# Router logits as transposes added up on VectorE, and ranks by five shifted bf16 matmuls, in a graph attention and mixture-of-experts kernel

## The chip, the cores and the metric

One core of one Trainium2 chip runs the whole program. The time is the device time of one execution in microseconds (us). Three runs of the kernel before gave a median of 1537.94 us (1537.70 to 1538.48). The profile is one more execution of the same program, traced by the hardware profiler.

## The reference

The layer takes `x`, 32 graphs of 512 nodes with 256 features, and a 0/1 adjacency matrix `adj` of 512 x 512 per graph:

```
v, q, k = relu(layernorm(x) @ W + b)            # one W and b for each
att     = softmax(q k^T * adj - 9e15 * (1 - adj))
x       = x + relu((att v) @ Wo + bo)
tokens  = layernorm(x)                          # 16384 tokens of 256
logits  = tokens @ router_w.T                   # 8 experts
weights, experts = top-2 of softmax(logits), weights scaled to sum 1
out     = x + tokens + sum over the two experts of weight * (gelu(tokens @ w1 + b1) @ w2 + b2)
```

Everything is float32. The experts are routed sparsely: a token is computed by its two experts alone.

## The kernel before

The program has two stages. In the attention stage (about 1000 us) one graph after another is computed, and each token's row is scattered to DRAM, to a region for each of its two experts. A short table then tells which block of 256 rows belongs to which expert, and in the expert stage 135 such blocks are loaded, computed and added to the output by indirect DMAs.

Every fp32 product of weight is made of three matmuls of rounded halves (hi x hi, hi x lo, lo x hi; `split3`, L994). ScalarE (ACT) rounds the high halves, VectorE (DVE) subtracts them for the low ones.

Each engine has its own program, written out by hand in the order in which it runs, tied to the others by semaphores. The attention stage is a software pipeline: in the step of graph g (`graph(g)` on each engine), the router of graph g-1 runs, and the ranks, gates and slots of graph g-2. Steps 2 to 29 run in a loop of two graphs per turn, steps 0, 1, 30 and 31 are written out. What matters here, by engine:

- **TensorE (PE)**, `graph` at L1066: scores of the four row tiles (L1074, with `route_ranks(g - 2)` ahead of the third), values (L1085), transposes of the probabilities (L1094, which wait for all four exponentials), transposes of the next graph's normalised input (`xnT`, L1004), the product with the values, three of the four q/k projections of graph g+1, the router's input transposes (`route_in`, L1020), the fourth projection, `route_logitsT` (L1028, L1031), the first half of the output projection, `route_logits` (L1037), the second half.
- **DVE**, `graph` at L777: masks (L785) and row minima (L790) of the four score tiles, with the gate sums of graph g-2 (L696 to L711) between them; gate weights, places and slots (L715 to L735); the low halves of values, probabilities and next input (L624); the two layer norms' statistics (L628 to L638); the low halves of the rest; then the output rows of the first half (L864), `route_choose` (L663: copy the logits, top 8, shift, indices, two one-hot rows, `chosen_bf`), and the output rows of the second half. In eight steps DVE also splits an expert matrix (L880) between two graphs.
- **ACT**: normalisation (L491), the router's exponential (L573), the four exponentials of the probabilities (L538), rounding (L503, L533, L544, L549, L508), and `logitsT` from PSUM to SBUF (L569).
- **GpSimd (POOL)**, `graph` at L442: the indirect DMAs that scatter the rows of graph g-2 (L430, after DVE's slots L735), the roots of the layer norms by power (`root`, L398 and L400), the second norm's rows (L407), token numbers (L414, L416), the residual add (L422), and the mask's complement for the next graph (L391).

The router: `route_logitsT` leaves 16 rows of 512 tokens in PSUM, the products with the high (rows 0 to 7) and the low half (rows 8 to 15) of the router's weights. ACT copies them to `logitsT`. `route_logits` turns them into token rows of 8 logits. For the ranks, each of the four 128-token tiles needs, per expert, the tokens chosen ahead of it in its own tile (the triangular matrix `before`) and all those of the tiles ahead (`ones_bf`); the fifth group of 8 columns is the graph's total, added to `carry`.

Of the kernel before, what the change touches and what calls it, by code (L numbers as in the profile page):

```python
# [18 lines left out]
P = 128  # L19
F32 = mybir.dt.float32  # L20
F32R = mybir.dt.float32r
BF16 = mybir.dt.bfloat16
U32 = mybir.dt.uint32
I32 = mybir.dt.int32
ALU = mybir.AluOpType
ACT = mybir.ActivationFunctionType
AX = mybir.AxisListType
# [6 lines left out]
def build_program(nc, x, adj, wv, bv, wk, bk, wq, bq, wo, bo, router_w, w1, b1, w2, b2, out):  # L34
    G, N, D = x.shape
    E = router_w.shape[0]
    T = N // P
# [27 lines left out]
    with ExitStack() as whole:  # L65
        def sb(stack, name, shape, dt):
            return stack.enter_context(nc.sbuf_tensor(name, shape, dt))

        def sem(name):
            return whole.enter_context(nc.semaphore(name))  # L70

        bank = [whole.enter_context(nc.psum_tensor(f"bank{i}", [P, 512], F32)) for i in range(8)]
# [4 lines left out]
        ident = sb(whole, "ident", [P, P], F32)  # L77
        ones = sb(whole, "ones", [P, P], F32R)
        before = sb(whole, "before", [P, P], BF16)
        ones_bf = sb(whole, "ones_bf", [P, P], BF16)  # L80
# [26 lines left out]
        def wait_apart(eng, what, value):  # L107

            eng.wait_ge(what, value)  # L109
            eng.sem_inc(waited_apart, 1)  # L110


        with ExitStack() as ph:
# [5 lines left out]
            b2_scratch = sb(ph, "b2_scratch", [P, D], F32R)  # L119
            router_rows = sb(ph, "router_rows", [E, D], F32)  # L120
            router_t = sb(ph, "router_t", [P, C, 2 * E], F32R)
            fold = sb(ph, "fold", [2 * E, E], F32)
            minus_half = sb(ph, "minus_half", [P, T], F32)
            id_f = sb(ph, "id_f", [P, T], F32)
            BACK = 4
# [38 lines left out]
            logitsT = sb(ph, "logitsT", [2 * E, N], F32)  # L164
            logits = sb(ph, "logits", [P, T, E], F32)
# [1 line left out]
            top8_at = sb(ph, "top8_at", [P, T, 8], U32)  # L167
            top2_at = sb(ph, "top2_at", [P, T, 2], F32)
            is_top = sb(ph, "is_top", [P, 2, T, E], F32)
            chosen_bf = sb(ph, "chosen_bf", [P, T, E], BF16)  # L170
            shifted = sb(ph, "shifted", [P, T, E], F32)
            expo = sb(ph, "expo", [P, T, E], F32)
            gate_sum = sb(ph, "gate_sum", [P, 4, T], F32)
            gates = sb(ph, "gates", [P, T, E], F32)
# [73 lines left out]
            chosen_ready = sem("chosen_ready")  # L248
# [9 lines left out]
            def rows_of(q, pair):  # L258

                return 16 * 2 * T * pair + (16 * (E + 7) if q == 1 else 0)  # L260

            route_step = sem("route_step")
# [346 lines left out]
            def vector_attention(dve):  # L609
# [50 lines left out]
                def wide(ap):  # L660
                    return ap.to_broadcast([P, T, E])

                def route_choose(g):  # L663

                    step = [0]

                    def then(i):
                        step[0] += 1
                        i.then_inc(route_step, 1)
                        dve.wait_ge(route_step, ROUTE * g + step[0])  # L670

                    dve.wait_ge(logits_psum, g + 1)
                    step[0] += 1
                    dve.tensor_copy(logits[:].rearrange("p t e -> p (t e)"), bank[3][:, 0:T * E]).then_inc(route_step, 1)
                    wait_apart(dve, route_step, ROUTE * g + step[0])
                    for t in range(T):
                        i = dve.max(top8[:, t, :], logits[:, t, :])
                    then(i)
                    dve.tensor_tensor(shifted[:], logits[:], wide(top8[:, :, 0:1]), ALU.subtract).then_inc(expo_in, 1)
                    for t in range(T):  # L680
                        i = dve.max_index(top8_at[:, t, :], top8[:, t, :], logits[:, t, :])
                    then(i)
                    then(dve.tensor_copy(top2_at[:], top8_at[:, :, 0:2]))
                    for k in range(2):
                        i = dve.tensor_tensor(is_top[:, k], expert_no[:].unsqueeze(1).to_broadcast([P, T, E]),
                                              wide(top2_at[:, :, k:k + 1]), ALU.is_equal)
                    then(i)
                    dve.tensor_tensor(chosen_bf[:], is_top[:, 0], is_top[:, 1], ALU.add).then_inc(chosen_ready, 1)
                    assert step[0] == CHOOSE


# [1 line left out]
                def gate_sums(g):  # L693
                    dve.wait_ge(expo_ready, g + 1)
                    dve.wait_ge(chosen_ready, g + 1)
                    dve.tensor_reduce(gate_sum[:, 0, :], expo[:], AX.X, ALU.add)  # L696
                    dve.tensor_tensor(gates[:], expo[:], chosen_bf[:], ALU.mult).then_inc(route_step, 1)

                def chosen_sum(g):
                    dve.wait_ge(route_step, ROUTE * g + CHOOSE + 1)  # L700
# [36 lines left out]
                def finish_routing(g, q):  # L737
                    gate_sums(g)
                    chosen_sum(g)
                    guard_sum(g)  # L740
                    invert_sum(g)
                    weights_and_ranks(g, q)
                    places(g)
                    places_top(g)
                    slots_out(g, q)
# [10 lines left out]
                dve.wait_ge(router_psum, 1)  # L756
                router_f = bank[7][:, 0:C * E].rearrange("p (c e) -> p c e", c=C)
                dve.tensor_copy(router_t[:, :, 0:E], router_f).then_inc(router_hi_made, 1)
                dve.tensor_tensor(fold[:], ident[0:2 * E, 0:E], ident[0:2 * E, E:2 * E], ALU.add)
                biases = bank[7][:, C * E:C * E + C * (E + 2)].rearrange("p (c e) -> p e c", c=C)  # L760
                dve.tensor_copy(b1_all[:], biases[:, 0:E, :])
                dve.wait_ge(router_hi_made, 1)
# [14 lines left out]
                def graph(g, q, first=False, last=False, load_after=True):  # L777
# [19 lines left out]
                    if late:  # L797
                        gate_sums(g - 2)
# [47 lines left out]
                    if not first and not last:  # L846
                        route_choose(g - 1)
# [52 lines left out]
                for i in range(2):  # L900
                    residual(G - 1, 1, i)
                stats2(G - 1, 1)
                route_choose(G - 2)

                def experts(some):
# [7 lines left out]
                for c in range(C):  # L913
                    route_in(G - 1, c)
                experts(range(EARLY_MATS + 2, EARLY_MATS + 4))
                route_choose(G - 1)
                finish_routing(G - 1, 1)

# [63 lines left out]
                for q in range(2):  # L982
                    i = dve.tensor_scalar(landed[:, q], bank[4][0:1, H * P:H * P + FIRST_LOADS], float(rows_of(q, G // 2) - rows_of(q, MIDDLE // 2)),
                                          float(rows_of(q, MIDDLE // 2)), ALU.mult, ALU.add)
# [6 lines left out]
            def tensor_attention(pe):  # L991
# [42 lines left out]
                def route_logits(g):  # L1034
                    wait_apart(pe, logitsT_ready, g + 1)
                    for t in range(T):
                        i = pe.matmul(bank[3][:, t * E:(t + 1) * E], logitsT[:, t * P:(t + 1) * P], fold[:], start=True, stop=True)  # L1037
                    i.then_inc(logits_psum, 1)

                def route_ranks(g):  # L1040

                    pe.wait_ge(chosen_ready, g + 1)
                    for t in range(T + 1):
                        dst = bank[2][:, t * E:(t + 1) * E]
                        if t < T:
                            i = pe.matmul(dst, before[:], chosen_bf[:, t, :], start=True, stop=(t == 0))
                        for s in range(t):
                            i = pe.matmul(dst, ones_bf[:], chosen_bf[:, s, :], start=(t == T and s == 0), stop=(s == t - 1))
                    i.then_inc(rank_psum, 1)

                xnT(0)
# [3 lines left out]
                for c in range(C):  # L1055
                    at = C * E + c * (E + 2)
                    i = pe.transpose(bank[7][:, at:at + E + 2], b_rows[:, c * P:(c + 1) * P], ident[0:E + 2, 0:E + 2])
# [8 lines left out]
                def graph(g, q, first=False, last=False):  # L1066
# [43 lines left out]
                    if last:  # L1110

                        for i2 in range(2):
                            project(g, i2)
                        route_in(g - 1, q)
                        route_logitsT(g - 1)
                        route_logits(g - 1)
                        return
# [10 lines left out]
                    if not first:  # L1128
                        route_logits(g - 1)
# [25 lines left out]
                route_in(G - 1, 1)  # L1155
                route_logitsT(G - 1)
                route_logits(G - 1)
                route_ranks(G - 1)

                pe.wait_ge(rows_found, 1)  # L1160
                for n, found in enumerate((block_row, not_early)):
                    for h in range(H):
                        at = (n * H + h) * P
                        i = pe.transpose(bank[4][0:1, at:at + P], found[:, h:h + 1], ident[:])
                i.then_inc(rows_turned, 1)
                pe.wait_ge(experts_found, 1)
                for n, found in enumerate((block_e, block_clash)):
                    for h in range(H):
                        at = (n * H + h) * P
                        i = pe.transpose(bank[5][0:1, at:at + P], found[:, h:h + 1], ident[:])  # L1170
# [304 lines left out]
        with nc.Block() as block:  # L1475

            @block.sync
            def _(sp):
                sync_attention(sp)
                sync_experts(sp)  # L1480

            @block.gpsimd
            def _(pool):
                gpsimd_attention(pool)
                gpsimd_experts(pool)

            @block.scalar
            def _(act):
                scalar_attention(act)
                scalar_experts(act)  # L1490

            @block.vector
            def _(dve):
                vector_attention(dve)
                vector_experts(dve)

            @block.tensor
            def _(pe):
                tensor_attention(pe)
                tensor_experts(pe)  # L1500
# [23 lines left out]
```

## Time and profile before

| | before |
|---|---|
| median of 3 runs | 1537.94 us (1537.70 to 1538.48) |
| the profiled execution | 1539.31 us |
| its span, first to last instruction | 1537.6 us |
| mean granted TensorE clock | 0.979 |
| PE busy | 1439.2 us (94%) |
| weight loads (PEld) busy | 1284.5 us (84%) |
| DVE busy | 1216.8 us (79%) |
| ACT busy | 929.3 us (60%) |
| POOL busy | 989.1 us (64%) |

The span is the time between the first and the last instruction that the profiler recorded; 1.7 us of the execution lie outside. Busy is the time in which an engine executes; matmuls are pipelined, so PE's busy time counts overlapping parts once. A share is an average over both stages: which wait ends last is seen only in the timelines. In a timeline each line has the start and the time of one instruction, or of several of the same kind in a row (x8). A bracket at its end tells how long the engine was idle ahead of it and whose result ended that.

### The profile page before, as it was taken

What the parts mean: (1) busy time and instruction counts of PE and PEld (TensorE: products, weight loads), DVE (VectorE), ACT (ScalarE), POOL (GpSimd) and SP (SyncE); (2) the same over time, 40 slices, a digit from 0 to 9 for tenths busy, and PEclk for the clock granted to TensorE, in tenths of its full rate; (3) what the DMA queues carried; (4) which work ended last, traced back from release to release, by engine and by line L of the source; (5) the groups of instructions that cost most, each with busy time, mean ns of one, the idle gap of its engine ahead of it and who ended that gap; (6) DMA issues with size and microseconds to landing.
All of it is one profiled execution on the core that took longest, in us unless ns stands there. A gap on an engine that the chain in (4) does not pass through costs nothing. (4 is left out here: it accounts for less than half of the span.)

```text
span 1537.6 us, 38265 instructions
## 1 busy us (share of the span) xinstructions
PE 1439.2 (94%) x9886; PEld 1284.5 (84%) x9887; DVE 1216.8 (79%) x3738; ACT 929.3 (60%) x1939; POOL 989.1 (64%) x951
## 2 busy tenths in 40 slices
PE   5999999999999999999999999499999999999992
PEld 4888888888888888888888888389999999999992
DVE  5789989988988898888888888767766767777661
ACT  4555565655656565555555655367777777777771
POOL 4254665566456546646655654748888888888886
PEclk9999999999999999999999999689999999999996
DMA  8434333433333343343334333278888888898875
GB/s 267 160 113 141 123 112 124 144 112 119 126 137 108 126 140 112 126 137 127 112 132 142 112 115 104 83 166 149 148 144 144 144 141 141 145 147 146 141 112 63
DMA packets 146291, 203.09 MB, mean 132 GB/s; under 512 B 14326, under 2 KB 103306, under 8 KB 146250
## 3 DMA queue, kind: packets, MB, share of 16 engines
q0 software_dynamic: 52560, 75.73, 28.4%
q1 hardware_dynamic: 93508, 126.77, 25.8%
q8 instruction: 15, 0.25, 0.1%
q14 instruction: 24, 0.20, 0.0%
q10 hardware_dynamic: 184, 0.15, 0.0%
HBM read 110.12 MB, written 92.48 MB: 132 GB/s over the span
## 5 line engine op out<-in xcount | busy, mean ns | idle before, releaser
L430 POOL DMA_INDIRECT rows_dram<-rows,slot x256 | 255.4, 998 | 355.7 <-DVE slot L735 277.4
L1271 POOL DMA_INDIRECT out_rows<-y,token x270 | 422.3, 1564 | 87.5 <-issue 44.0
L1408 PE MATMUL bank<-xT_hi,now 128*128 128x256 f32 x540 | 164.3, 304 | 0.0
L538 ACT ACTIVATE prob<-prob,neg_max 128x512 f32<-128x512 f32 x128 | 92.1, 720 | 102.4 <-DVE neg_max L790 102.4
L1408 PE MATMUL bank<-w_hi,h_hi 128*128 x540 | 153.0, 283 | 0.0
L1410 PE MATMUL bank<-xT_hi,now 128*128 128x256 f32 x540 | 152.9, 283 | 0.0
L1409 PE MATMUL bank<-xT_lo,now 128*128 128x256 f32 x540 | 152.5, 282 | 0.0
L1410 PE MATMUL bank<-w_hi,h_lo 128*128 x540 | 152.4, 282 | 0.0
L1409 PE MATMUL bank<-w_lo,h_hi 128*128 x540 | 152.4, 282 | 0.0
L491 ACT ACTIVATE xn<-x_norm,norm_bias,rstd 128x256 f32<-128x256 f32 x128 | 66.6, 591 | 117.4 <-POOL norm_bias L400 117.4
L1366 DVE COPY token<-xrow 128x2 uint32<-128x2 uint32 x135 | 31.7, 235 | 127.3 <-DMA out_rows<-y,token 123.9
L624 DVE TENSOR_TENSOR qk_lo<-bank,qk_hi 128x512 fp32r<-128x512 f32 x128 | 88.1, 688 | 54.9 <-ACT bank L509 54.7
L1312 ACT ACTIVATE h_hi<-bank,b_all 128x256 fp32r<-128x256 f32 x270 | 113.3, 471 | 26.9 <-PE bank L1410 16.9
L1296 ACT CAST xT_hi<-bank 128x512 fp32r<-128x512 f32 x135 | 79.2, 587 | 80.9 <-PE bank L1424 79.0
L1357 DVE TENSOR_SCALAR y<-bank,gate 128x256 f32<-128x256 f32 x270 | 117.0, 475 | 2.3 <-PE bank L1410 2.3
L508 ACT ACTIVATE qk_hi<-bank,bias_qk 128x512 fp32r<-128x512 f32 x128 | 89.3, 698 | 35.8 <-PE bank L998 31.6
L1312 ACT ACTIVATE bank<-bank,b_all 128x256 f32<-128x256 f32 x270 | 109.7, 452 | 0.0
L549 ACT CAST oT_hi<-bank 128x512 fp32r<-128x512 f32 x64 | 37.5, 586 | 116.8 <-PE bank L998 113.2
L1302 ACT CAST now<-w_hi 128x512 fp32r x135 | 83.8, 621 | 39.3 <-issue 25.0
L996 PE MATMUL bank<-qk_hi 128*128 128x512 f32 x256 | 103.6, 405 | 2.1 <-DVE qk_lo L624 2.1
L996 PE MATMUL bank<-w_hi,v_hi 128*128 128x512 f32 x256 | 103.6, 405 | 0.9 <-DVE w_hi L624 0.9
L1376 DVE TENSOR_TENSOR h_lo<-bank,h_hi 128x512 fp32r<-128x512 f32 x135 | 92.6, 686 | 14.7 <-ACT bank L1312 13.5
(217 smaller groups left out, 4949.2 us busy)
## 6 DMA issues: line engine op xcount, KB each, us to landing
xrow<-rows_dram SPq DMA_DIRECT2D x135, 272.0 KB, 3.4
adj_t<-in_adj SPq DMA_DIRECT2D x32, 1024.0 KB, 5.4
x_norm<-in_x SPq DMA_DIRECT2D x32, 512.0 KB, 3.5
x_res<-in_x SPq DMA_DIRECT2D x32, 512.0 KB, 4.0
out_rows<-x SPq DMA_DIRECT2D x32, 512.0 KB, 2.9
out_rows<-y,token POOLq DMA_INDIRECT x270
w_lo<-in_L_ffn_w SPq DMA_DIRECT2D x16, 256.0 KB, 6.4
rows_dram<-rows,slot POOLq DMA_INDIRECT x256, 2.5
```

The source lines that it names most:

```text
L430: pool.indirect_dma_start(rows_dram, bass.IndirectOffsetOnAxis(ap=slot[:, q, k, t:t + 1], axis=0), rows[:, q, t, :], None).then_inc(scatte ...
L508: act.activation(qk_hi[:, u, :], bank[4 + u][:], ACT.Relu, bias=bias).then_inc(qk_hi_ready, 1)
L538: act.activation(prob[:, t, :], prob[:, t, :], ACT.Exp, bias=neg_max[:, t:t + 1], scale=-1.0, accum_out=row_sum[:, t:t + 1]).then_inc(prob ...
L624: return dve.tensor_tensor(dst, src, hi.bitcast(F32), ALU.subtract)
L996: pe.matmul(dst, a_hi, b_hi, start=start, stop=False)
L1271: pool.indirect_dma_start(out, bass.IndirectOffsetOnAxis(ap=token[:, s, t:t + 1], axis=0), y[:, s, t, :], None, compute_op=ALU.add).then_i ...
L1312: i = act.activation(h_hi[:, s % HSLOTS, c, :] if half else full, full, ACT.Gelu, bias=b1_all[:, bass.ds(e, 1), c:c + 1].rearrange("p o c ...
L1357: i = dve.tensor_scalar(y[:, s, t, :], bank[4 + s % YBANKS][:, t * D:(t + 1) * D], gate[:, s, t:t + 1], None, ALU.mult)
L1376: dve.tensor_tensor(both(h_lo[:, s % HSLOTS]), bank[2 + s % 2][:], both(h_hi[:, s % HSLOTS]).bitcast(F32), ALU.subtract).then_inc(h_lo_don ...
L1408: pe.matmul(dst, a_hi, b_hi, start=start, stop=False)
L1409: pe.matmul(dst, a_hi, b_lo, start=False, stop=False)
L1410: return pe.matmul(dst, a_lo, b_hi, start=False, stop=stop)
```

## The change

Two functions of TensorE's program change, and what goes with them on DVE.

`route_logits`: each of the four 16 x 128 pieces of `logitsT` was multiplied by `fold`, a 16 x 8 matrix of two stacked identities, which turned it and added the two halves in one fp32 matmul. Now each is transposed to 128 x 16, and DVE adds the halves: `logits` is no longer a copy of 32 columns from PSUM but a sum over two, read in a strided order. `fold` goes, and with it one DVE instruction at the start.

`route_ranks`: 4 + 10 bf16 matmuls of 8 columns each become one of 40 columns with `before` and four with `ones_bf`, of 32, 24, 16 and 8 columns, each shifted by one tile against its target. `chosen_bf` gets a fifth group of zeros (set once at the start), so that the total falls out as a fifth tile.

```
-            fold = sb(ph, "fold", [2 * E, E], F32)
-            chosen_bf = sb(ph, "chosen_bf", [P, T, E], BF16)
+            chosen_bf = sb(ph, "chosen_bf", [P, T + 1, E], BF16)
...
-                    dve.tensor_copy(logits[:].rearrange("p t e -> p (t e)"), bank[3][:, 0:T * E]).then_inc(route_step, 1)
+                    dve.tensor_reduce(logits[:], bank[3][:, 0:T * 2 * E].rearrange("p (t h e) -> p t e h", t=T, h=2),
+                                      AX.X, ALU.add).then_inc(route_step, 1)
...
-                dve.tensor_tensor(fold[:], ident[0:2 * E, 0:E], ident[0:2 * E, E:2 * E], ALU.add)
+                dve.memset(chosen_bf[:, T], 0.0)
...
                     for t in range(T):
-                        i = pe.matmul(bank[3][:, t * E:(t + 1) * E], logitsT[:, t * P:(t + 1) * P], fold[:], start=True, stop=True)
+                        i = pe.transpose(bank[3][:, t * 2 * E:(t + 1) * 2 * E], logitsT[:, t * P:(t + 1) * P],
+                                         ident[0:2 * E, 0:2 * E])
                     i.then_inc(logits_psum, 1)
...
-                    for t in range(T + 1):
-                        dst = bank[2][:, t * E:(t + 1) * E]
-                        if t < T:
-                            i = pe.matmul(dst, before[:], chosen_bf[:, t, :], start=True, stop=(t == 0))
-                        for s in range(t):
-                            i = pe.matmul(dst, ones_bf[:], chosen_bf[:, s, :], start=(t == T and s == 0), stop=(s == t - 1))
+                    chosen = chosen_bf[:].rearrange("p t e -> p (t e)")
+                    pe.matmul(bank[2][:, 0:(T + 1) * E], before[:], chosen, start=True, stop=False)
+                    for s in range(1, T + 1):
+                        i = pe.matmul(bank[2][:, s * E:(T + 1) * E], ones_bf[:], chosen[:, 0:(T + 1 - s) * E], start=False, stop=(s == T))
                     i.then_inc(rank_psum, 1)
```

## Rows read from the trace of the kernel before

**Rows 1.** List of waits: waiter, line, releaser, us in total, times, longest

```profile
PEld bank L1094 <- ACT prob L538: 20.8, 29, 1.7
```

**Rows 2.** Timeline of PE, probability transposes: start us, us, engine, line, operation

```profile
121.58 1.97 PE L1094 MATMUL bank<-ident,prob 128*128 128x128 f32 x16 [1.53 <-ACT prob L538]
...
511.83 1.97 PE L1094 MATMUL bank<-ident,prob 128*128 128x128 f32 x16
...
542.52 1.97 PE L1094 MATMUL bank<-ident,prob 128*128 128x128 f32 x16 [1.44 <-ACT prob L538]
```

**Rows 3.** Timeline of ACT, the graph whose transposes start at 511.83

```profile
503.85 2.08 ACT L491 ACTIVATE xn<-x_norm,norm_bias,rstd 128x256 f32<-128x256 f32 x4 [4.21 <-POOL norm_bias L400]
...
511.59 0.19 ACT L538 ACTIVATION_READ_ACCUMULATOR prob<-prob,neg_max 128x1 f32 x1
```

**Rows 4.** Timeline of DVE, the same graph and the next router step

```profile
506.08 0.19 DVE L696 TENSOR_REDUCE gate_sum<-expo 128x4 f32<-128x32 f32 x1 [0.85 <-ACT expo L573]
...
513.76 0.16 DVE L735 CAST slot<-slot_f 128x8 uint32<-128x8 f32 x1
...
519.60 0.17 DVE L638 TENSOR_SCALAR var_eps<-mv 128x4 f32<-128x4 f32 x1
...
530.24 0.19 DVE L674 COPY logits<-bank 128x32 f32<-128x32 f32 x1
...
530.99 0.82 DVE L679 TENSOR_TENSOR shifted<-logits,top 128x32 f32<-128x32 f32 x1
```

**Rows 5.** Timeline of POOL, the same stretch

```profile
519.95 1.04 POOL L398 TENSOR_TENSOR rstd<-var_eps,minus_half 128x4 f32<-128x4 f32 x1 [0.33 <-DVE var_eps L638]
...
529.37 2.39 POOL L422 TENSOR_TENSOR x<-x,rows 128x1024 f32<-128x1024 f32 x1
```

**Rows 6.** Timeline of PE, logits block, scores and ranks, each with what follows

```profile
499.88 1.05 PE L1037 MATMUL bank<-fold,logitsT 16*128 16x8 f32 x8
500.86 0.39 PE L996 MATMUL bank<-wo_hi,oT_hi 128*128 128x256 f32 x1
...
502.39 0.40 PE L996 MATMUL bank<-qk_hi 128*128 128x512 f32 x1
...
505.14 0.20 PE L1046 MATMUL bank<-chosen_bf,before 128*128 128x8 bf16 x2
...
505.51 0.48 PE L996 MATMUL bank<-qk_hi 128*128 128x512 f32 x1
```

**Rows 7.** Timeline of PE, the four small transposes of the start

```profile
12.35 0.38 PE L1054 MATMUL bank<-ident,router_rows 8*128 8x8 f32 x2
12.58 0.36 PE L1057 MATMUL bank<-ident,y_sb 10*128 10x10 f32 x2
```

**Rows 8.** Groups of DVE by line and shape: count | busy us, mean ns | idle before

```profile
L731 DVE TENSOR_REDUCE slot_f<-place_top 128x8 f32<-128x64 f32 x32 | 6.7, 208 | 0.1
```

**Rows 9.** Timeline of DVE, masks of the second and third score tile of graph 2

```profile
84.72 0.69 DVE L785 SCALAR_TENSOR_TENSOR prob<-bank,adj_t 128x512 f32<-128x512 f32 x1 [0.48 <-PE bank L998]
...
86.55 0.69 DVE L785 SCALAR_TENSOR_TENSOR prob<-bank,adj_t 128x512 f32<-128x512 f32 x1 [0.36 <-PE bank L998]
```

**Rows 10.** Last graph's logits: stretch with PE and PEld busy, granted clock, DMA share; DVE's timeline

```profile
984.30:986.30 2.00, 1.84 (x8) 1.77 (x8) 0.50 0.28 87
...
986.26 0.19 DVE L674 COPY logits<-bank 128x32 f32<-128x32 f32 x1 [2.65 <-PE bank L1037]
```

**Rows 11.** Timeline of PE, scores of the first graph

```profile
26.33 0.47 PE L996 MATMUL bank<-qk_hi 128*128 128x512 f32 x1 [2.14 <-DVE qk_lo L624]
...
28.16 0.63 PE L997 MATMUL bank<-qk_lo,qk_hi 128*128 128x512 f32 x1
...
31.43 0.40 PE L996 MATMUL bank<-qk_hi 128*128 128x512 f32 x1
```

**Rows 12.** Timelines of ACT and DVE, the next graph's input after its transposes

```profile
514.27 0.58 ACT L503 CAST xnT_hi<-bank 128x512 fp32r<-128x512 f32 x1 [0.56 <-PE bank L1004]
...
515.03 0.68 DVE L624 TENSOR_TENSOR xnT_lo<-bank,xnT_hi 128x512 fp32r<-128x512 f32 x1
```

More of the change, by code:

```diff
@@ L687, in route_choose @@
                     then(i)
-                    dve.tensor_tensor(chosen_bf[:], is_top[:, 0], is_top[:, 1], ALU.add).then_inc(chosen_ready, 1)
+                    dve.tensor_tensor(chosen_bf[:, 0:T], is_top[:, 0], is_top[:, 1], ALU.add).then_inc(chosen_ready, 1)
                     assert step[0] == CHOOSE
@@ L696, in gate_sums @@
                     dve.tensor_reduce(gate_sum[:, 0, :], expo[:], AX.X, ALU.add)
-                    dve.tensor_tensor(gates[:], expo[:], chosen_bf[:], ALU.mult).then_inc(route_step, 1)
+                    dve.tensor_tensor(gates[:], expo[:], chosen_bf[:, 0:T], ALU.mult).then_inc(route_step, 1)
                 def chosen_sum(g):
```

## The prediction

> **What bounds the kernel now.** I read the page first: PE is busy 94% of the span, DVE 79%, so PE looks like the bound, and PE time saved like time won. The list of waits says otherwise for the attention stage: PE's weight load for the probability transposes (L1094) waits for ACT's exponential in 29 graphs, 20.8 us in all [rows 1]. The timelines of one pair of graphs show why. The last exponential's row sum is read out until 511.59 + 0.19 = 511.78 and PE's transposes start at 511.83 [rows 2, 3]; the same 0.05 us stands between the two in each of the 29. In nine of them the profile counts 1.28 to 1.53 us of idle PE ahead of the transposes (the first is 121.58 with 1.53, the last 542.52 with 1.44); eight of these are the graphs ahead of which DVE also splits an expert matrix, one follows a late POOL [rows 2].
>
> So I follow the exponentials back. DVE starts the routing sums of the older graph (L696) at 506.08 after 0.85 us of waiting for ACT's `expo`; ACT got to it late because its normalisation (L491) waited 4.21 us for POOL's `norm_bias` [rows 3, 4]. POOL waits for no other engine from the root at 519.95 to that `norm_bias`'s successor, and the root waits for DVE's `var_eps` (519.60 + 0.17) [rows 4, 5]. From 506.08 to there DVE has no idle time. DVE sums, DVE statistics, POOL, ACT, DVE sums: a ring of 29.3 us in which no PE instruction of the changed lines stands. A second tie inside it: DVE's `shifted` (L679) takes 0.82 us instead of 0.19 because it ends with POOL's residual add, 529.37 + 2.39 = 531.76 against 530.99 + 0.82 = 531.81 [rows 4, 5]; so it does in 29 of 32 graphs.
>
> **The change part by part.** *Logits to rows.* Now eight records, from 499.88 to the next matmul's start at 500.86: 0.98 us a graph, 0.1225 each [rows 6]. A transpose leaves one record where the fp32 matmul leaves two: the two router and two bias transposes of the start, of 8 and 10 rows, took 12.35 to 12.58 + 0.36 = 12.94, 0.59 us for four, started 0.115 apart, with TensorE at its lower level [rows 7]. Four of them in place of eight records: I take half of 0.98, a gain of 0.49 (bounds: 0, if a transpose costs as much as both records; 0.75, if they start twice as close at full level).
>
> *Ranks.* Fourteen bf16 matmuls take 505.14 to 505.51, 0.37 us, 0.026 each [rows 6]. Five of 40, 32, 24, 16 and 8 columns: 0.13 at that pace, a gain of 0.24 (bounds 0.1, at twice that pace, and 0.3). PE thus has 0.73 us less to do per graph, all of it ahead of the transposes that wait for the exponentials anyway. The wait grows by 0.73 and the ring doesn't shorten: 0 in the graphs from the fourth on. What hides it is the ring; without it the change would be worth 0.73 in each.
>
> *Reduction for copy.* The copy (530.24) takes 0.19 us [rows 4]. Of a reduction of 64 elements the trace has L731, 208 ns [rows 8]; the output here is four times as wide. Bounds -0.01 to +0.06, taken +0.03. In the loop it lies under L679's wait for POOL, which has 0.6 us to give, and the copy starts about 0.1 us earlier with its logits: 0. Not hidden in the last two graphs: +0.03 each. The memset for `fold`: one small DVE instruction for another, 0.
>
> *Would POOL hold the reduction too?* L679 reads two SBUF tiles and is held; the copy, which reads PSUM alone, runs in 0.19 in the same stretch [rows 4, 5]. No reduction stands there, so the cost is between 0 and 0.74 us a graph; I take 0, by the copy, which has the same source. The Trainium skill ("SBUF — State Buffer", section "Who interferes with whom") says that on trn2 `tensor_reduce` never contends for the port shared with GpSimd, which would make the rival on it below impossible; no row here shows that for this operand.
>
> *Graph 2.* Only here is DVE still behind PE: it waits 0.48 and 0.36 us for scores [rows 9]. Logits 0.49 and ranks 0.24 earlier move its masks, exponentials and slots by 0.73, and POOL's ring starts that much earlier: -0.73, once (bounds 0 and -0.84).
>
> *The last graph.* The chain is serial there. Its logits take 1.84 us with the clock at 0.50, and DVE waits 2.65 us for them [rows 10]. With four transposes at the pace of the start, 0.59: -1.25 (bounds -0.85, from 1.84 halved and a little for the pipeline's end, and -1.4). With the two reductions -1.2. The ranks lie under DVE's gate sums. Table, first row loads and experts follow on this chain.
>
> *The wait that the change lengthens.* Nine PE waits go from 1.28 - 1.53 to 2.0 - 2.3 us. The trace has one of that size within matmul work: 2.14 us before 26.33. What followed: the eight 512-column matmuls from 28.16 to 31.43 took 3.27 us, 0.41 each, TensorE's 1.2 GHz level; twelve of the same shape from 502.39 to 505.14 took 2.75, 0.23 each [rows 6, 11]. At that pace eight take 1.84: 1.4 us lost. The waits of 1.28 to 1.53 were not followed by this: the 16 transposes behind them take 1.97 us, as behind the short wait at 511.83 [rows 2]. After the longer waits PE has the probability and `xnT` transposes before it, and these stand close before the ring: ACT's `xnT_hi` waits 0.56 us for PE, ends at 514.85, and DVE's `xnT_lo` needs it at 515.03, on its way to `var_eps` [rows 12]. 0.18 of a delay is hidden, the rest moves `var_eps`, the root and all behind. Price of a fall: between 0 (it comes after the transposes) and 1.4 - 0.18 = 1.2; taken 1.2, because all 24 transposes follow in the next 3 us. How many of nine: 2.2 is close to the wait that fell and well above 1.53, the longest that stayed. I take five (bounds 0 and 9): +6.0.
>
> The Trainium skill ("TensorE: Matmul & The Clock Gate", section "HAM oscillation — how this bites in real kernels") tells of a kernel, with longer waits than these, that fell at every tile, since every tile had the same wait. By that all nine fall, +10.8, and the time would be 1546.8; the trace has shown one fall in one such wait.
>
> *Sum.* -0.73 - 1.2 + 6.0 = +4.1 us. Against its own execution, 1539.31 us with 1537.6 of span and 1.7 around it: 1543.4. That execution lies 1.4 above the median of the runs shown, so against 1537.94: 1542.0.
>
> **The rivals.** *The clock holds* at 2.2 us: for it, nine waits up to 1.53 behind which it held, with the same dense work around them; against it, 26.33. The sum is then -1.9: 1536.0, no change. It decides if fewer than two graphs fall.
>
> *PE is the bound after all*, in 30 graphs 0.73 us each, -22: 1514.8 with the tail. For it only the busy share; against it, that PE's transposes follow the exponentials by 0.05 us in 29 graphs.
>
> *POOL holds the reduction* until 531.76. L677 and L679 follow it, 0.74 us later. In the graphs without an expert split the 0.85 us of waiting before L696 covers it; in the eight with one it doesn't: +5.9 - 1.9 = +4.0, 1541.9 with the clock up, 1547.9 with it down.
>
> **How the numbers follow.** The forecast (some graphs fall) 0.66, 1542.0, its own range 1538 to 1546 (three to eight falls of 0.7 to 1.2 us, less 1.9); clock holds 0.25, 1535 to 1537.5; PE bound 0.04; reduction held 0.05. What this kernel's measurement can tell from no change is about 0.2%, 3.1 us: slower means above 1541.0. Of the forecast's 0.66 two thirds lie there, 0.44, and 0.49 with the held reduction; 0.45 within (a third of the forecast, nearly all of the second case); 0.06 faster (PE bound, and a little of the second case). Range over the cases 1535.0 to 1546.5.
>
> **What would show it.** Right: L1094's waits grow by some 0.7 us in every graph, the period of 58.6 us for a pair of graphs without experts stays, and between 110 and 550 us there are stretches in which 512-column matmuls or transposes start about twice as far apart, each followed by a late `var_eps` and root. The logits block is 0.5 us shorter, the ranks' 0.24. L679 still ends with POOL's add. The last logits take about 0.6 us instead of 1.84. Wrong: granted clock and spacing unchanged behind the nine waits (then 1536), PE's waits before L1094 unchanged and the period shorter (then PE was the bound), a reduction of 0.9 us (then POOL holds it).

## The result, and the profile after

The changed kernel takes 1545.64 us in the median of five runs (1539.70 to 1547.03), the kernel before beside it 1538.48 (1537.70 to 1539.07): a ratio of 1.0039, 95% interval 1.0025 to 1.0054. It is slower, by 0.4%, although TensorE has 23 us less to do (PE busy 1415.9 us instead of 1439.2). The profiled execution took 1545.64 us with a span of 1543.9, 6.3 more than before.

Where the lines of the kernel after are named, those behind the removed `fold` are one lower than before: the probability transposes of L1094 are L1093, `var_eps` L637, the logits L673; some in between are the same. First the group of the probability transposes in the list of the costliest groups (count, busy us, mean ns, idle before and its releaser), then the weight loads' wait in the list of waits:

```profile
L1093 PE MATMUL bank<-ident,prob 128*128 128x128 f32 x512 | 72.3, 302 | 41.2 <-ACT prob L537 41.2
```

```profile
PEld bank L1093 <- ACT prob L537: 47.1, 29, 2.6
```

The wait that was 20.8 us in 29 graphs [rows 1] is now 47.1 in the same 29, 0.91 more in each. What PE saves it spends here, as long as the same exponential releases it. The timeline of PE after shows three of these transposes: an ordinary graph, and two ahead of which DVE has split an expert matrix.

```profile
148.83 1.97 PE L1093 MATMUL bank<-ident,prob 128*128 128x128 f32 x16 [0.96 <-ACT prob L537]
...
179.52 3.57 PE L1093 MATMUL bank<-ident,prob 128*128 128x128 f32 x16 [2.41 <-ACT prob L537]
182.93 1.04 PE L1004 MATMUL bank<-ident,xn 128*128 128x128 f32 x8
...
487.98 1.97 PE L1093 MATMUL bank<-ident,prob 128*128 128x128 f32 x16 [2.34 <-ACT prob L537]
```

Behind 0.96 us of waiting, 16 transposes take 1.97 us. Behind 2.41 the same 16 take 3.57. Behind 2.34, in the third line, they take 1.97 again. The windows say what differs (start and end, length, PE busy, granted clock, DMA share, GB/s):

```profile
148.50:152.50 4.00, 3.67 (x28) 1.00 0.94 343
180.00:184.00 4.00, 4.00 (x24) 0.64 0.90 332
487.50:491.50 4.00, 3.52 (x27) 1.00 0.92 324
```

A mean of 0.64 over these four microseconds is TensorE's 1.2 GHz level for most of them, 2.4 GHz for the rest. Note that PE looks fullest, 4.00 of 4.00, where it does least, 24 matmuls. Such slow transposes follow six of the eight waits of 2.34 to 2.44 us, those that begin at 179.52, 240.99, 302.42, 363.87, 425.32 and 547.95; not the ones at 119.53 and 487.98, and not the ninth long wait of before, which is now 1.56. I call each of the six a fall.

What a fall costs is read on DVE, in the same two graphs, and on ACT ahead of it. ACT, rounding of the next graph's first transposed input:

```profile
151.27 0.58 ACT L502 CAST xnT_hi<-bank 128x512 fp32r<-128x512 f32 x1 [0.57 <-PE bank L1004]
...
183.57 0.59 ACT L502 CAST xnT_hi<-bank 128x512 fp32r<-128x512 f32 x1 [1.45 <-PE bank L1004]
```

DVE, its low half and the end of the statistics:

```profile
156.60 0.17 DVE L637 TENSOR_SCALAR var_eps<-mv 128x4 f32<-128x4 f32 x1
...
184.19 0.69 DVE L623 TENSOR_TENSOR xnT_lo<-bank,xnT_hi 128x512 fp32r<-128x512 f32 x1 [1.35 <-ACT xnT_hi L502]
...
188.77 0.16 DVE L637 TENSOR_SCALAR var_eps<-mv 128x4 f32<-128x4 f32 x1
```

ACT's wait of 0.56 us for PE [rows 12] is 1.45, and `xnT_lo`, which followed its predecessor at once, waits 1.35. `var_eps` starts 156.60 - 148.83 = 7.77 us behind the probability transposes in the graph without a fall and 188.77 - 179.52 = 9.25 behind them in the graph with one: 1.48 later. The next graph's transposes start at 210.28, 30.76 us after 179.52. In the kernel before, the same two graphs' transposes stand on these lines:

```profile
181.55 1.97 PE L1094 MATMUL bank<-ident,prob 128*128 128x128 f32 x16 [1.46 <-ACT prob L538]
...
210.82 1.97 PE L1094 MATMUL bank<-ident,prob 128*128 128x128 f32 x16
```

They are 29.27 us apart, so the kernel after takes 1.49 more here, the same within 0.01: the ring hands the whole delay on.

The two edits themselves. PE, the logits block and the ranks, with what follows each:

```profile
166.11 0.42 PE L1037 MATMUL bank<-ident,logitsT 16*128 16x16 f32 x4
166.46 0.39 PE L996 MATMUL bank<-wo_hi,oT_hi 128*128 128x256 f32 x1
...
170.71 0.19 PE L1045 MATMUL bank<-chosen_bf,before 128*128 128x40 bf16 x1
170.75 0.24 PE L1047 MATMUL bank<-chosen_bf,ones_bf 128*128 128x32 bf16 x4
170.85 0.47 PE L996 MATMUL bank<-qk_hi 128*128 128x512 f32 x1
```

Four transposes hold PE for 166.46 - 166.11 = 0.35 us instead of 0.98, five rank matmuls for 0.14 instead of 0.37 [rows 6]. The reduction is in DVE's groups by shape, and in one timeline with `shifted` and POOL's residual add (the last line is POOL's):

```profile
L673 DVE TENSOR_REDUCE logits<-bank 128x32 f32<-128x64 f32 x32 | 6.9, 216 | 1.4 <-PE bank L1037 1.4
```

```profile
626.73 0.21 DVE L673 TENSOR_REDUCE logits<-bank 128x32 f32<-128x64 f32 x1
...
627.51 0.86 DVE L679 TENSOR_TENSOR shifted<-logits,top 128x32 f32<-128x32 f32 x1
```

```profile
625.93 2.40 POOL L421 TENSOR_TENSOR x<-x,rows 128x1024 f32<-128x1024 f32 x1
```

The reduction runs in 0.21 us in the middle of POOL's add (625.93 to 628.33), while `shifted` is held to that add's end (627.51 + 0.86 = 628.37), as before [rows 4, 5]. The last graph, PE and DVE:

```profile
991.56 0.57 PE L1037 MATMUL bank<-ident,logitsT 16*128 16x16 f32 x4 [0.76 <-ACT logitsT L568]
```

```profile
992.17 0.23 DVE L673 TENSOR_REDUCE logits<-bank 128x32 f32<-128x64 f32 x1 [1.38 <-PE bank L1037]
```

Its block takes 0.57 us instead of 1.84, and DVE waits 1.38 for it instead of 2.65 [rows 10], 1.27 less. The difference of the spans, by the starts of the probability transposes graph by graph:

| | forecast | profile after less before, us |
|---|---|---|
| up to the first graph's transposes (35.82, before 36.84) | 0 | -1.0 |
| graph 2 (period 27.87, before 28.82) | -0.73 | -0.95 |
| falls | 5 x 1.2 = +6.0 | 6 x 1.48 = +8.9 |
| other graphs, some 0.01 each | 0 | +0.4 |
| last transposes to the end (581.9, before 582.9) | -1.2 | -1.0 |
| sum | +4.1 | +6.3 |

The first line is no effect of the change: the same transposes start at 36.05 us and at 37.46 in the profiles of two kernels below whose start is that of the kernel after.

### The profile page after: what moved, and what is told of

It is laid out like the page before. It is cut to its first block and busy times, and to the rows that moved or that the text cites. A ratio compares the mean times of both kernels' runs of the same rounds, so it can differ in the third digit from the quotient of the medians.

```text
span 1543.9 us, 37433 instructions
## 1 busy us (share of the span) xinstructions
PE 1415.9 (92%) x9470; PEld 1261.6 (82%) x9471; DVE 1220.8 (79%) x3738; ACT 930.5 (60%) x1939; POOL 989.7 (64%) x951
## 5 line engine op out<-in xcount | busy, mean ns | idle before, releaser
L1093 PE MATMUL bank<-ident,prob 128*128 128x128 f32 x512 | 72.3, 302 | 41.2 <-ACT prob L537 41.2
```

## The experiments

Theory 1: PE's saved time goes into its wait for the exponentials, the clock falls behind the longer waits, and that is all that makes the kernel slower; without it the change is worth 2 us. Rivals: one of the edits costs time by itself (the reduction, the ranks), or the falls come from PE's new instructions and not from the wait.

**Unused work in the wait.** The kernel after, with four matmuls that nobody reads ahead of the wait:

```
+                    if not early(g):
+                        for _ in range(4):
+                            pe.matmul(bank[3][:], ones[:], qk_hi[:, C, :], start=True, stop=True)
                     pe.wait_ge(prob_ready, 4 * g + 4)
```

> The changed kernel with four 512-column matmuls (0.92 us, into a free PSUM bank, their result unused) put between the values and the wait for the exponentials, from the third graph on. Theory 1 (the lengthened wait lets TensorE's clock fall, and the ring pays): PE's idle time before the transposes goes back from 2.4 to about 1.5 us in the nine graphs, no fall, no 30.7 us period in the even graphs; what is left is the early gain of graph 2 and the shorter last logits, about 1.9 us: 1536.5 us (1535.5 to 1538). Theory 2 (the reduction or the transposes cost the time wherever they stand): 1545 us or more, since PE work is only added.

1537.26 us (1536.11 to 1539.05), ratio to before 0.9989 (0.998 to 0.9998). The timeline of PE where the kernel after fell:

```profile
177.75 1.09 PE L1092 MATMUL bank<-qk_hi,ones 128*128 128x512 f32 x4
180.18 1.97 PE L1096 MATMUL bank<-ident,prob 128*128 128x128 f32 x16 [1.34 <-ACT prob L537]
181.98 1.04 PE L1004 MATMUL bank<-ident,xn 128*128 128x128 f32 x8
```

The transposes take 1.97 us in all 29 graphs and the granted clock from 110 to 560 us is 1.00 (0.98 in the kernel after). The kernel does more and is faster, by 8 us against the kernel after. The edits are all still there, so none of them costs what was lost.

**Two instead of four.**

> The changed kernel with two unused 512-column matmuls ahead of the wait instead of four: the waits of the expert graphs go from 2.34 - 2.44 to about 1.9, between 1.7 (ranks alone, no fall) and 2.17 (logits alone, six falls). Theory 1 says only that the falls are fewer than six: 0 to 4, 1537 to 1544. Rival (it is the amount of PE work in the graph, not the wait's length): as with four, none or as without, six.

1543.10 us (1540.37 to 1548.35), ratio 1.0021 (1.0007 to 1.0036). The profiled execution, one of the slower at 1546.87, has six falls behind eight waits of 1.89 to 2.03 us, more than the 0 to 4 expected. One of the six began late: behind the transposes' start at 120.19 the granted clock is 1.00 up to 121.5 us and 0.50 from 121.6 to 125.0, and the next transposes come about 0.8 us late, half of a full fall's price. The PE timeline has the same wait with and without one:

```profile
180.87 1.97 PE L1096 MATMUL bank<-ident,prob 128*128 128x128 f32 x16 [1.89 <-ACT prob L537]
...
240.89 3.56 PE L1096 MATMUL bank<-ident,prob 128*128 128x128 f32 x16 [1.95 <-ACT prob L537]
```

The time lies between those with none and four. Six falls is the number that the rival expected: above 1.9 us a longer wait didn't bring more of them in the profiles here, and one wait's length doesn't say whether it will be followed by one. That the amount of PE's work decides, as the rival has it, is ruled out by the split's move below: there PE has as little to do as in the kernel after, the waits are short, and nothing falls.

**Less work in another place.** The kernel before without the lo x hi third of the values' products (its values are less exact): PE has about 0.9 us less to do ahead of the transposes, in matmuls that the change doesn't touch.

```
-                                i = split3(dst, xnT_hi[:, c, t * P:(t + 1) * P], xnT_lo[:, c, t * P:(t + 1) * P],
-                                           w_hi["v"][:, c, :], w_lo["v"][:, c, :], False, c == C - 1)
+                                pe.matmul(dst, xnT_hi[:, c, t * P:(t + 1) * P], w_hi["v"][:, c, :], start=False, stop=False)
+                                i = pe.matmul(dst, xnT_hi[:, c, t * P:(t + 1) * P], w_lo["v"][:, c, :], start=False, stop=(c == C - 1))
```

> The kernel before, with its own logits and ranks, that leaves out the low-by-high matmul of the values (8 of 28 matmuls a graph, 0.94 us of PE work ahead of the same wait). Theory 1: the wait grows from 1.44 to about 2.4 us, the clock falls behind it in four to seven of the nine graphs at 1.5 us each, and the kernel gets slower by doing less: 1543 to 1548 us. Theory 2: nothing of the change is in it, 1537.5 to 1538.5 us.

1549.24 us (1547.87 to 1550.49), ratio 1.0068 (1.0053 to 1.0084): slower by doing less, a little more than expected. The waits of the eight split graphs are 2.37 to 2.45 and six falls are back, two of which began late, as here:

```profile
180.93 2.47 PE L1094 MATMUL bank<-ident,prob 128*128 128x128 f32 x16 [2.39 <-ACT prob L538]
183.18 1.92 PE L1004 MATMUL bank<-ident,xn 128*128 128x128 f32 x8
```

The granted clock is 1.00 from 180.95 to 182.20 us and 0.50 from 182.30 to 185.60, so most of this fall lies on the transposes of the next input. Transposes of logits, shifted ranks and the reduction are all absent here: none of them is needed for a fall.

**Half of the change.** The logits' half alone (the fourteen rank matmuls of before put back):

```
-                    chosen = chosen_bf[:].rearrange("p t e -> p (t e)")
-                    pe.matmul(bank[2][:, 0:(T + 1) * E], before[:], chosen, start=True, stop=False)
...
+                    for t in range(T + 1):
+                        dst = bank[2][:, t * E:(t + 1) * E]
+                        if t < T:
+                            i = pe.matmul(dst, before[:], chosen_bf[:, t, :], start=True, stop=(t == 0))
...
```

> The changed logits (transposes and reduction) with the fourteen rank matmuls of before. Theory 1: the wait is 1.44 + 0.65 = 2.1 us, as long as the one that was followed by a fall at the start: two to six falls, less 1.7 of gain, 1539.5 to 1546 us. Theory 2 with the cost in the logits: 1545 us in each run; with the cost in the ranks: 1537 us.

1544.55 us (1543.68 to 1547.35), ratio 1.0041 (1.0026 to 1.0057). The waits are 2.17 to 2.26 us; six falls follow the eight, one of which began late.

The ranks' half alone, first version: the fp32 matmul by `fold` and the copy are back, and at the start DVE makes both `fold` and the zero tile, one instruction more than in either kernel.

```
+                dve.tensor_tensor(fold[:], ident[0:2 * E, 0:E], ident[0:2 * E, E:2 * E], ALU.add)
                 dve.memset(chosen_bf[:, T], 0.0)
```

> The five shifted rank matmuls with the logits of before (fp32 matmul with the folding matrix, copy). Theory 1: the wait is 1.44 + 0.23 = 1.7 us, between the longest after which the clock held (1.53) and the shortest after which it fell (2.14): no fall or one or two, 1537.5 to 1541 us. Theory 2 with the cost in the logits: 1538.2 us; with the cost in the ranks: 1545 us.

1591.88 us (1589.23 to 1592.26), ratio 1.0338. No theory had 53 us. DVE's first masks (the group of its mask line: busy, mean, idle before and releasers) show it:

```profile
L786 DVE SCALAR_TENSOR_TENSOR prob<-bank,adj_t 128x512 f32<-128x512 f32 x128 | 87.8, 686 | 49.5 <-issue 45.9 <-PE bank L999 3.1
```

DVE stood idle for 45.9 us with nothing to wait for that the profile shows; in the kernel after the same group has 3.3 us idle in all. The time lies in seven gaps of 6.2 to 6.8 us ahead of the first mask of every second graph from the fifth on. DVE's loop with the expert splits has eight turns, so there are seven jumps back to its start. The second version leaves the zero tile to POOL, so that DVE runs as many instructions as before:

```
+                    pool.memset(chosen_bf[:, T], 0.0)
...
-                dve.memset(chosen_bf[:, T], 0.0)
+                dve.tensor_tensor(fold[:], ident[0:2 * E, 0:E], ident[0:2 * E, E:2 * E], ALU.add)
```

> The five shifted rank matmuls alone; the fp32 matmul by `fold` and the copy stay. The zero tile is set by POOL, so that DVE runs as many instructions as in the kernel before (the first version of this experiment had one more). PE does 0.23 us less a graph, so the waits of 1.44 to 1.53 us grow to 1.65 to 1.8. Theory 1 (a wait of that length is seldom or never followed by half rate; only those above 2 us are): 0 to 2 falls of 1.5 us, 1537.5 to 1541. Rival (any longer wait than 1.53 falls): 1543 to 1547 with six falls. Rival (the 53 us of the first version came from the rank matmuls): about 1590 again; then the extra DVE instruction had no part in it.

1539.64 us (1538.22 to 1541.40), ratio 0.9999 (0.9989 to 1.0008). The waits are 1.63 to 1.70 us, and none is followed by a fall. The ranks alone change nothing that can be measured; it takes the logits' 0.63 us to bring the waits to where the clock falls.

**One instruction more.** The kernel before with a memset on DVE of a tile that nobody reads, ahead of its two loops, or between them:

```
                 dve.tensor_tensor(fold[:], ident[0:2 * E, 0:E], ident[0:2 * E, E:2 * E], ALU.add)
+                dve.memset(one_more[:], 0.0)
```

> The kernel before with one more DVE instruction at the start (a memset of a tile that nothing reads, 0.1 us, ahead of the two loops). Theory A (in the first version of the ranks experiment DVE stood still in the first loop because its code lay one instruction further on, and part of it was fetched again in every turn): some 50 us slower, about 1590, with DVE idle by issue in graphs 4 to 17 and some 59 packets of instructions on that queue instead of 24. Theory B (it was something of the rank matmuls together with the fold): 1538 to 1541, 24 packets.

> The same memset between DVE's two loops, so that the first loop lies where it lay. Theory A: the first loop runs as before, the second is shifted by one instruction; 1538 to 1541 if only the first loop's place matters, or slower in graphs 18 to 29 alone (5 to 6 us a turn of two graphs, up to 36 us) if the second loop is hit. Theory B: 1538 to 1541.

Ahead: 1592.62 us in the median of two runs, ratio 1.0344 (1.0314 to 1.0374). Between: 1539.47, ratio 0.9996 (0.9985 to 1.0007). With the instruction ahead of the loops, DVE's timeline has the gap at the start of a turn, and the instructions' queue of the DMAs (packets, MB, share) has more than twice its traffic:

```profile
150.25 0.69 DVE L787 SCALAR_TENSOR_TENSOR prob<-bank,adj_t 128x512 f32<-128x512 f32 x1 [6.58 <-issue]
```

```profile
q14 instruction: 60, 0.48, 0.1%
```

In the kernels before and after, and with the instruction between the loops, that queue has 24 packets and 0.20 MB. Between 140 and 560 us, where the seven standstills lie, it moves 34 packets with the instruction ahead of the loops, four of them from 143 to 151 us, around the first standstill; in the kernel before, and with the instruction between the loops, it moves none there. So what DVE stands still for is instructions, brought in anew at each jump back, because the first loop begins one instruction later. The standstills add up to 7 x 6.5 = 46 us, part of which stands where DVE waited anyway: by the starts of their probability transposes, the seven graphs with a standstill are 39.7 us longer than in the kernel before, and the seven behind them 12.7. The latter goes with the slow transposes that follow PE's waits of 5.4 to 7 us (3.67 us for the 16 behind the first), but wasn't taken apart further. No expert split stands ahead of these seven waits and the clock falls at every one, so a fall doesn't need the split ahead of it. The Trainium skill ("Advanced Engine Details and Errata", section "ISA Cache") says that an engine's instruction cache has two lines of 256 instructions. From that one can argue that a loop that reaches into a third is fetched in every turn; the packets agree with it, but no run here shows the lines themselves. The kernel after swaps one DVE instruction for one, and so is spared.

**The reduction alone.** The fp32 matmul keeps its cost but multiplies by a 16 x 16 identity, and DVE adds the halves:

```
-                        i = pe.matmul(bank[3][:, t * E:(t + 1) * E], logitsT[:, t * P:(t + 1) * P], fold[:], start=True, stop=True)
+                        i = pe.matmul(bank[3][:, t * 2 * E:(t + 1) * 2 * E], logitsT[:, t * P:(t + 1) * P], ident[0:2 * E, 0:2 * E], start=True, stop=True)
```

> The kernel before with the reduction alone: the fp32 matmul takes a 16 x 16 identity instead of `fold`, so that PE does what it did, and DVE adds the halves. Theory 1 (the reduction is 0.025 us longer than the copy and lies under the wait for POOL's residual add; PE's wait stays below 1.6 us): 1538.0 to 1540.0, no fall in the loop. Rival (the reduction, by its strided read or by POOL, is what made the kernel slower): 1543 to 1546, with waits unchanged and no falls.

1540.52 us (1538.26 to 1543.77) beside 1539.88 for the kernel before, ratio 1.0005 (0.9995 to 1.0014); waits of 1.43 to 1.52 in the split graphs, and no fall. The median is 0.5 us above the expected range, but the kernel before stands 1.4 us above its first runs there. The reduction costs nothing that can be measured.

**The wait itself taken away.** In eight graphs the wait is long because DVE's expert split stands at the head of the graph's masks. Here it is moved to later in the same graph, behind three of the four low halves of the next graph's queries and keys (the expectation below speaks of seven of eight, but a graph has four):

```
                     graph(2 * i, 1)
-                    expert_lo(i - 1)
...
-                    graph(2 * i + 1, 0)
+                    graph(2 * i + 1, 0, split=i)
...
+                            if split is not None and u == 2 * C - 1:
+                                expert_lo(split - 1)
                             qk(g + 1, u)
```

In the kernel after:

> The changed kernel with DVE's expert split moved from between two graphs to later in the second one, behind seven of its eight q/k projections' low halves, out of the stretch that the exponentials wait for. Theory 1 (the split is why PE waits 1.4 us longer in eight graphs; without that, the wait is about 1.0 in all graphs and nothing falls): periods of 29.3 us in all graphs, no granted clock of 0.5 between 110 and 550 us, and 8 x 1.41 + 6 x 1.48 us less: 1524 to 1527. Rival (the split is on DVE's path wherever it stands, the ring is DVE's own work): the period stays 30.7, waits above 2 us somewhere else, 1537 to 1546.

And in the kernel before:

> The kernel before with the same move of the split. Theory 1: 8 x 1.41 us less, 1526 to 1528.5, with waits of 0.2 to 0.3 us. The changed kernel with the move should then be 1 to 3 us faster than this one: the change's own worth (graph 2 and the last graph) once no clock falls. Rival (what the change costs has another cause than the clock behind the long waits): the changed kernel with the move is 5 to 8 us slower than this one, as without the move.

After with the move: 1528.51 us (1526.78 to 1529.34), ratio 0.9923 (0.991 to 0.9937). Before with the move: 1530.41 (1529.16 to 1531.27), ratio 0.9935 (0.9922 to 0.9949). PE's timeline in the kernel after with the move, two graphs in a row that had 30.69 and 29.27 us in the kernel before:

```profile
178.72 1.97 PE L1095 MATMUL bank<-ident,prob 128*128 128x128 f32 x16 [1.08 <-ACT prob L537]
...
208.21 1.97 PE L1095 MATMUL bank<-ident,prob 128*128 128x128 f32 x16 [1.15 <-ACT prob L537]
```

No wait is above 1.6 us, nothing falls, the granted clock from 110 to 560 us is 1.00, and the change made in this kernel is 1.9 us faster than the kernel without it, where without the move it was 6 slower by the ratio. The medians lie 1.5 and 1.9 us above what was expected. The kernel before stands 1.4 above its first runs there; besides, a pair of graphs takes 29.37 + 29.45 = 58.82 us in the kernel before with the move, 1.15 less than the 59.97 with the split in front and not 1.41, so part of the split still stands in the ring. The kernel after with the move is the fastest of all; beside the kernel before with the move, its slowest run (1529.34) lies 0.2 us above the other's fastest.

| kernel | waits of the eight split graphs, us | falls in its profile | ratio to before |
|---|---|---|---|
| before | 1.43 to 1.53 | 0 | 1 |
| reduction alone | 1.43 to 1.52 | 0 | 1.0005 |
| ranks alone | 1.63 to 1.70 | 0 | 0.9999 |
| after, two fillers | 1.89 to 2.03 | 6, one late | 1.0021 |
| logits alone | 2.17 to 2.26 | 6, one late | 1.0041 |
| after | 2.34 to 2.44 | 6 | 1.0039 |
| before, less work in the values | 2.37 to 2.45 | 6, two late | 1.0068 |
| after, four fillers | 1.34 to 1.56 | 0 | 0.9989 |
| after, split moved | 1.04 to 1.13 | 0 | 0.9923 |

## Why the forecast came out as it did

The mechanism was the one forecast: slower, by clock falls behind some of the lengthened waits, with the change's own gains behind them. Several of its sizes were off: +4.1 us was forecast, and it was +6.3 in the profiles and +7.2 in the medians. The 1545.64 us lie at the upper edge of the forecast's own range, 1538 to 1546. That the trace of the kernel before held a fall to read a price from was luck: the wait of 2.14 to 2.15 us ahead of the first graph's scores [rows 11] stands in all thirteen profiles here, and in five of them the granted clock stays at 1.00 behind it.

- **What bounds the kernel: held.** The transposes follow the exponentials by 0.05 us in the same 29 graphs, and the ring's period of an undisturbed pair stays at 58.6 to 58.7 us. The rival "PE is the bound" is out: 23 us less on PE, and no graph behind graph 2 is shorter.
- **Logits block: under-sized.** Forecast 0.49 us of gain by the start's transposes at the lower clock [rows 7]; it was 0.98 - 0.35 = 0.63. I had kept 0.75 as a bound for the full clock, and the truth lies between. That those transposes ran at the lower level isn't in the granted clock, of which the trace has no record before 21 us; it shows in the eight input transposes just ahead of them, 1.94 us where the loop's take 1.04. **Ranks:** 0.24 forecast, 0.23 measured.
- **Graph 2:** -0.73 forecast, -0.95 measured. DVE's two waits for scores [rows 9] are gone. Most of the difference is the larger gain in the logits, 0.63 + 0.23 = 0.86; the last 0.09, beyond the bound of -0.84, I can't place. The profiles of the two halves put it with the logits: graph 2's period is 28.07 with these alone (-0.75) and 28.60 with the ranks alone (-0.22).
- **Last graph:** -1.25 for its logits, and 1.27 measured on DVE's wait; -1.0 in that pair of profiles from the last transposes to the end.
- **Reduction: held.** 216 ns against the copy's 191, forecast +30 ns; alone it costs nothing that can be measured. POOL doesn't hold it. The Trainium skill ("SBUF — State Buffer", section "Who interferes with whom") had it that `tensor_reduce` isn't held; the trace agrees, with 0.21 us in the middle of POOL's add, for an operand in PSUM.
- **Falls: the term that was mis-sized.** Five of nine at 1.2 us was +6.0; it was six at 1.48, +8.9. The price: I took 1.4 us of delay and 0.18 of cover from eight matmuls of the first graph [rows 11, 12]. The 16 transposes alone lose 1.60 (3.57 against 1.97), little of which is covered. The count: the waits grew by 0.9 and not by 0.73, which doesn't explain it, as with the logits alone, at 2.17 to 2.26 us, it was six too; the ninth wait, behind the late POOL, rose only from 1.28 to 1.56 us. More falls, and each dearer: both errors go the same way.
- **Nine of nine**, as the Trainium skill's kernel that fell at every tile ("TensorE: Matmul & The Clock Gate", section "HAM oscillation — how this bites in real kernels") suggested, was too many here: two waits of 2.34 and 2.44 were followed by full speed. With eight equal waits in a loop the number of falls was neither none nor all.
- **The clock holds** was the other serious case, priced at -1.9 us. The same change measured 1.8 us faster than before with the four fillers in (1539.10 to 1537.26) and 1.9 faster with the split moved in both kernels (1530.41 to 1528.51). The price was right, the condition wasn't met. With the fillers that is partly luck, since they take graph 2's gain away again (its period is 28.79); the pair with the split moved has it (27.87 against 28.82).

The five runs after spread over 7.3 us, those of before over 1.4 (21 later ones over 4.6). Five falls of 1.48 us would make 7.4. Each run's mean granted clock points the same way: it is 0.977 in the run of 1539.70 us and 0.975 or 0.976 in the four others, and with two fillers 0.977 and 0.978 in the two fastest runs, 0.973 and 0.975 in the two slowest. So the faster executions had more clock, as fewer falls would give; how many falls a run had is shown for the profiled ones alone.

What stays open is why, of waits of the same length with the same work around them, some are followed by a fall and some not. It differs between kernels which graphs are spared (119.53 and 487.98 after; 180.02 and 487.11 with the logits alone), and the wait at the start, the same in every profile, is followed by a fall in eight of thirteen.

## What to carry to other kernels

Work saved on TensorE ahead of a wait that another engine ends was worth less than nothing here, since some of the longer waits were followed by matmuls at half rate, and these stand on the ring. So before a PE saving is made, look at which wait it will lengthen and how long that wait becomes; shorten that wait first (here by moving DVE's split), and the saving turns from 6 us lost into 2 us won. When an experiment adds an instruction to an engine with a long loop, keep the count ahead of the loop the same, or the place of the loop is tested along with the edit.

## What the runs showed of the hardware

- One DVE instruction of 0.1 us ahead of a loop cost 53 us, in seven standstills of 6.2 to 6.8 us at the jumps back, with 60 packets of instructions instead of 24. The same instruction behind that loop cost nothing.
- Falls were seen behind waits as short as 1.9 us and not behind 27 waits of 1.2 to 1.7 (nine each with the ranks alone, with the reduction alone and in the kernel before).
- A fall can begin late: with less work in the values, the clock fell 1.3 us behind the start of the 16 transposes, which took 2.47 us instead of 3.57, and the eight behind them 1.92 instead of 1.04.
- Four 16-row fp32 transposes started 0.07 us apart at the full clock, and the four of 8 and 10 rows at the start 0.115 apart at the lower one [rows 7]; the eight records of the fp32 matmuls took 0.12 each at the full clock [rows 6].
